# A graph attention layer: VectorE converts its share of the adjacency at the beginning of a quad's turn

**Trace summary.** The page is one execution under the profiler, slowest core; times in us unless marked ns, Lnnn a source line. Parts: engine busy times, 40 slices in busy tenths (PEclk is TensorE's granted clock), DMA queues, the critical chain, the costliest instruction groups (busy, mean ns, idle before and its releaser), DMA issues.

```text
span 854.7 us, 18480 instructions
## 1 busy us (share of the span) xinstructions
PE 826.0 (97%) x7384; PEld 717.1 (84%) x7384; DVE 636.6 (74%) x1689; ACT 450.4 (53%) x550; POOL 74.3 (9%) x171
## 2 busy tenths in 40 slices
PE   6799999998999999999999999999999999999996
PEld 4588788887888888888888888888888888888885
DVE  5898975888767778777776777767687876777875
ACT  3787888884445454444444453444445444545442
POOL 3576740000000000000000000000000000000000
PEclk9899999999999999999999999999999999999998
DMA  8688989987999999999999999998999999999991
GB/s 337 247 323 341 360 335 354 378 307 276 388 360 362 363 361 351 371 361 375 369 357 355 345 360 363 372 365 332 365 354 357 388 370 366 354 367 342 360 354 56
DMA packets 50950, 294.93 MB, mean 345 GB/s; under 512 B 5552, under 2 KB 5936, under 8 KB 18096
## 3 DMA queue, kind: packets, MB, share of 16 engines
q1 hardware_dynamic: 50320, 292.71, 90.7%
q10 hardware_dynamic: 544, 1.05, 0.4%
HBM read 285.34 MB, written 8.39 MB: 344 GB/s over the span
## 4 chain that ended last, share of the span: by engine, by line
PE 83%; DVE 5%; ACT 4%; POOL 3%; issue 3%; DMA 1%; SPq 0%; DVEq 0%; POOLq 0%; ACTq 0%
PE ps L905 74%; PE ps L872 7%; ACT stage L732 2%; PE ps L853 2%; DVE mask L439 1%; POOL mean_part L363 1%; DVE stats L403 1%; POOL rstd L346 1%; ACT mask L776 1%; ACT g L739 1%; DMA adj_sb<-in_adj_tiled 1%; DMA w_a<-in_w 0%; DVE rows L467 0%; DVE mean_var L406 0%; DVE g L431 0%
## 5 line engine op out<-in xcount | busy, mean ns | idle before, releaser
L905 PE MATMUL ps<-t_all,mask 128*128 128x258 f16 (+1 forms) x4160 | 528.5, 273 | 2.2 <-DVE mask L439 2.2
L905 PEld LDWEIGHTS ps<-t_all,mask 128*128 128x128 fp8e4 x4160 | 401.4, 97 | 62.2 <-DVE mask L439 2.7
L776 ACT ACTIVATE mask<-adj_sb 128x2048 uint8<-128x2048 int32 x133 | 253.4, 1908 | 267.9 <-DMA adj_sb<-in_adj_tiled 237.8
L905 PE MATMUL ps<-g,mask 128*128 128x258 f16 (+1 forms) x1664 | 250.7, 272 | 0.0
L450 DVE TENSOR_TENSOR mask<-mask 128x512 uint16<-128x512 uint16 x208 | 88.2, 424 | 133.8 <-ACT mask L776 129.5
L905 PEld LDWEIGHTS ps<-g,mask 128*128 128x128 fp8e4 x1664 | 160.6, 96 | 23.2
L439 DVE TENSOR_SCALAR mask<-adj_sb 128x2048 uint8<-128x2048 int32 x123 | 150.4, 1223 | 27.3 <-DMA adj_sb<-in_adj_tiled 25.5
L853 PE MATMUL ps<-g,mask 128*128 128x257 f16 x1024 | 117.0, 276 | 12.9 <-ACT mask L776 6.6
L853 PEld LDWEIGHTS ps<-g,mask 128*128 128x128 fp8e4 x1024 | 99.7, 98 | 30.3 <-ACT mask L776 7.4
L792 ACT ACTIVATE stage<-ps 128x258 f32<-128x258 f32 (+1 forms) x182 | 70.1, 385 | 90.7 <-PE ps L905 83.7
L453 DVE TENSOR_TENSOR mask<-mask 128x256 uint16<-128x256 uint16 x208 | 60.7, 292 | 7.1
(11 more groups left out here) (86 smaller groups left out, 330.4 us busy)
## 6 DMA issues: line engine op xcount, KB each, us to landing
adj_sb<-in_adj_tiled SPq DMA_DIRECT2D x256, 1024.0 KB, 7.2
rows<-in_x SPq DMA_DIRECT2D x32, 256.0 KB, 7.9
out<-rows SPq DMA_DIRECT2D x31, 256.0 KB, 3.8
t_all<-in_x SPq DMA_DIRECT2D x14, 512.0 KB, 4.4
t_all<-in_x ACTq DMA_DIRECT2D x2, 512.0 KB, 5.4
out<-rows SPq DMA_DIRECT2D x2, 128.0 KB, 1.7
w_a<-in_w SPq DMA_DIRECT2D x1, 128.0 KB, 4.2
w_col<-in_ww SPq DMA_DIRECT2D x1, 0.5 KB, 2.6
```

The lines of the kernel that those rows point to most:

```text
L776: nc.scalar.activation(mask[:, halves_of(n)[0], :], adj_sb[:, slot, :], ACT.Tanh, scale=STEEP).then_inc(act_masks, 1)
L905: done = nc.tensor.matmul(sums, fast_planes(n)[:, plane, c, :], moving, start=pair == 0, stop=pair == PAIRS - 1)
```

**Timings so far.**

- time, median of 3 executions: 859.76 us (856.95 to 860.75)
- the profiled execution's own time: 856.27 us
- its span: 854.7 us
- busy: TensorE matmuls: 826.0 us (97%)
- busy: VectorE: 636.6 us (74%)
- busy: ScalarE: 450.4 us (53%)
- VectorE busy in 80 to 100 us, in 100 to 120 us: 18.32 us, 17.57 us
- data moved in 80 to 100 us, in 100 to 120 us: 304 GB/s, 363 GB/s
- chain that ended last, matmuls of L905, L872, L853: 74%, 7%, 2% of the span

**Computes.**

```python
h = jnp.maximum(_layernorm(x, axis=-1), 0.0)        # x: 8192 x 256 float32
s1 = h @ W1.T + b1
s2 = h @ W2.T
u = s1 @ w + bw[0]                                  # w = Ww[0]
v = s2 @ w
att = jnp.where(adj > 0, u[:, None] + v[None, :], NEG_BIG)   # adj: 8192 x 8192 int32
att = jax.nn.softmax(att, axis=1)
prop = att @ h
adj_mask = (jnp.sum(adj, axis=1) > 0)[:, None]
prop = adj_mask * prop + (1.0 - adj_mask) * h
out = x + 0.5 * prop + 0.5 * h
```

**Change tried.** From quad 2 on, VectorE's conversion is at the beginning of the turn, ahead of statistics and logit parts; for quads 0 and 1 it stays where it was.

```diff
             for quad in range(QUADS):
+                if quad >= 2:
+                    for n in (2 * quad, 2 * quad + 1):
+                        if not by_act(n):
+                            make_mask(n)
                 if 1 <= quad < QUADS - 2:
                     statistics(quad + 2)
                     logit_parts(quad + 2)
                 low_parts(quad)
                 if quad - 1 in EARLY_QUADS:
                     low_quad(quad - 1)
                 for n in (2 * quad, 2 * quad + 1):
-                    if not by_act(n):
+                    if not by_act(n) and quad < 2:
                         make_mask(n)
                 if quad in EARLY_QUADS:
                     sum_quad(quad)
```

**After the run.** The edit cost 2.0% of the run time.

The change made the kernel slower: 876.67 us in the median of 4 executions (875.70 to 877.73) against 860.17 us for the kernel before, a ratio of 1.0197 with a 95% interval of 1.0174 to 1.0219, or 16.5 us.

What follows compares the result with a forecast made beforehand. The prediction took TensorE to bound the first phase, with VectorE nearly as busy. It summed 3.2 us gained and some 2.5 us given back to about 1 us faster, 859 us, range 854 to 865.

Steps and rivals of the forecast that it cites:

- What bounds the phase: From 29.31 us on in the first phase, TensorE bounds the kernel: nearly gapless matmuls, 3.57 us for each pair.
- The gain of 3.2 us: At loads 16, 22 and 28, TensorE's gaps of 0.86, 1.65 and 0.65 us mostly vanish, together 3.2 us gained.
- The wait at the head: Turn 12, load 25: lands near 108 us, VectorE stands about 1.5 us; low parts near 114 instead of 111.57 us.
- The wait as a single cost: Turns 3, 6, 9 and 12: waits delay low parts, partly inside waits VectorE has anyway; some 2.5 us given back.
- The other side: Four late-load head waits delay statistics, GpSimd, ScalarE, 2 us each beyond what they hide: near 865 us; chance of slower 0.21.

**Why the prediction was wrong.**

The main cause of the measured 16.5 us: at the head of the turn VectorE waits 5.5 to 6.0 us for the second load of a quad, and the statistics of the quad after next stand behind that wait. GpSimd's scales, ScalarE's g and ScalarE's next two conversions stand behind work on these statistics in the code of their engines. Loads go out in order, so the next such load can't go out before those conversions have freed the slots of the two loads ahead of it. That closes a cycle of 27.7 us for three quads, where the same conversions were 22.9 us apart before. With only the second loads (7, 13, 19, 25, 31) moved to the head the kernel took 884.17 us; with only the first loads moved it took 861.18 us; with the conversion put behind statistics and logit parts, but still ahead of the low parts, 858.12 us; and with those five loads left out, so that their conversions wait for nothing, 860.03 us, all against 858.73 us for the kernel before.

Point by point:

- **What bounds the phase.** The prediction took TensorE as the bound and, in its sum, asked of each turn only when the low parts are done. That holds for the kernel before, whose gaps in the phase sum to 4.15 us; in the one after, VectorE's wait sets the pace. With TensorE's four long gaps filled by matmuls that nothing reads, its clock stayed at full speed behind them and the time was 878.02 us, not to be told from the 876.67 us with the gaps.
- **The gain of 3.2 us.** The three gaps of 0.86, 1.65 and 0.65 us that ended with VectorE's conversion did vanish. But with only the first load of a quad converted at the head of the turn TensorE's gaps summed to 5.8 us, against 4.15 us before, 4.45 us of them ended by ScalarE's conversions, and the time stood (ratio 1.0009, 0.9986 to 1.0033). A gap's last releaser is not its only one: this term was worth nothing that the runs resolve.
- **The wait at the head, the step that failed first.** The prediction let load 25 land 7.7 us after its issue and VectorE stand 1.5 us, with turns 3, 6 and 9 milder. Measured were 11.3 us (issue 114.42, conversion 125.72 us), a wait of 6.04 us, and 5.58, 5.54 and 6.02 us in the other three turns. From the issue of the first block of rows of x ahead of load 25 to the landing of load 25 the prediction allowed 10 us, for one such block and three loads (3.67 MB). There are two blocks, since one goes out ahead of each odd load, and it now goes out early as well; and load 26 goes out at 119.92 us, while load 25 is still on its way. By the rate, 365 GB/s in 111.5 to 125.7 us, some 5.2 MB moved in that time (an estimate): the second block's 0.5 MB and about 1 MB of load 26 are the difference. In the kernel before, the stretch from the first block's issue at 97.93 us to the conversion of load 25 at 113.16 us was 15.2 us; in the one after, from 111.52 us, it was 14.2 us. Load 25 followed that block by 2.9 us instead of 9.3 us and came 1.0 us sooner for it: issued early, it went into transfers that were busy (94% in 111.5 to 125.7 us) and landed late all the same.
- **The wait as a single cost, the step that failed most.** The prediction booked each wait once, against the low parts of the same quad, and let part of it fall into waits that VectorE had anyway. It comes back in every round instead, and nothing is made up in between. The link is the statistics: with load 7 converted at 42.54 us in one kernel and 42.65 us in the other, ScalarE's exponents came at 44.23 us where the statistics stood ahead of the wait and at 50.76 us where they stood behind it, and its next conversion at 47.48 against 54.20 us. The other path, late low parts that hold up TensorE, is not needed for it: with TensorE's gaps filled the profile's chain ran through statistics, GpSimd and ScalarE in all four rounds, through no low parts and no matmul, and three rounds took 82.8 us against 83.1 us.
- **The other side.** The prediction named this chain, statistics, GpSimd and ScalarE in turn, as the strongest way to slower, but priced it at 2 us a turn beyond what it hides. It is 4.8 us for each round of three quads, four rounds long, which gives 19 of the 20.1 us by which the first phase ends later in the trace. So the chain was foreseen but left out of the sum, and its size was missed.
- **What the prediction did not speak of.** Of TensorE's books after, 8.3 us are matmuls at the low clock behind the gaps. They look like a second loss and are none of their own: with the clock kept up behind the four gaps the phase's matmuls took 111.3 us instead of 117.9 us, and TensorE waited longer instead.

The Trainium skill, in "PSUM — Partial Sum Buffer", section "Engine vs sequencer instructions", calls the queues of ScalarE, VectorE and GpSimd strictly first in, first out. The traces agree, and the whole loss rests on it: from 37.07 to 42.65 us VectorE stood before a conversion whose data was on its way, while statistics of x that was already there stood behind it; with the two swapped, the statistics ran at 36.98 us.

In one of the four rounds of the kernel after (from 69.90 to 86.85 us) the profile's chain is drawn through the low parts and TensorE's matmuls instead of GpSimd. But there too ScalarE stood for 7.23 us until GpSimd gave it the logits at 77.68 us, and from then on it worked without a break until its two conversions were done at 85.97 us.

One thing is open: what late low parts would cost by themselves, if the statistics were in time. With the conversion behind statistics and logit parts both came earlier, and the kernel built for it, with the low parts right behind the conversion and the statistics behind these, made another cycle (898.94 us).

**What to carry to other kernels.**

On an engine that works in order, put a wait for data behind all work that others hang on and that needs no data that is late; ask first at which turns the data is there, and for how long the engine would stand where it is not: here the same move cost nothing that the runs resolve for loads 4, 10, 16, 22 and 28, with waits of at most 3.2 us, and cost everything for 7, 13, 19, 25 and 31, with waits of 5.5 to 7.0 us. Before pricing a new wait as one stall, follow what it delays for a whole round of the buffers: if the chain comes back to the issue of the next such load, the wait sets a new pace and is paid in every round. And a gap that ended with one engine is worth its length only if everything else that TensorE waits for there was done well before.

**What the runs showed of the hardware that was not expected.**

Three loads and two blocks of x issued within 2.9 us (111.52 to 114.42 us) had landed 14.2 us after the first issue, where the same five, issued over 9.3 us in the kernel before, had taken 15.2 us; a fourth load joined them on the way in both kernels. In the kernel after the transfers were 94% busy in these 14.2 us. Just before, the transfers had stood still, 0.00 of their share from 108 to 110 us. How much was moved followed the release of the slots: 365 GB/s in 111.5 to 125.7 us, 164 GB/s in 125.7 to 139 us, and between 20 and 160 us the queue that issues the transfers waited 110.4 us for ScalarE's conversions and 5.9 us for VectorE's. And a clock at 0.50 for 4 us (104 to 108 us) cost no time here: with it kept at full speed the kernel took 878.02 us instead of 876.67 us, because the engine that it slowed was the one that waited.
